# The last head pair's sums and store moved into the output projection, its weights and first rows loaded a pair earlier, the context keys' rotation given to GpSimd

### What is the reference?

```python
def _attn(xq, ctx, wq, wkv, wo, bo):
    q = _heads(xq @ wq)
    k, v = jnp.split(ctx @ wkv, 2, axis=-1)
    k, v = _heads(k), _heads(v)
    q, k = _rope(q, sq, cq), _rope(k, sk, ck)
    sim = jnp.einsum('bhnd,bhmd->bhnm', q, k) * DH ** (-0.5)
    a = jax.nn.softmax(sim, axis=-1)
    o = jnp.einsum('bhnm,bhmd->bhnd', a, v)
    return merged(o) @ wo + bo

attn_in = _adaln(x, cond, ln1...)
x = _attn(attn_in, attn_in, sa_wq, sa_wkv, sa_wo, sa_bo) + x
x = _attn(_adaln(x, cond, ln1...), _ln(context), ca_wq, ca_wkv, ca_wo, ca_bo) + x
x = gelu(_adaln(x, cond, ln2...) @ ff_w1 + ff_b1) @ ff_w2 + ff_b2 + x
```

### What does the change do?

Six things. (1) The last pair's chain (sums out, compact in, reciprocals, inverses out and spread, multiplication, store) leaves the self-attention block and is written into po: SP issues its DMAs between loads(0) and loads(5), DVE takes the reciprocals after the low half of group 1's second chunk and multiplies after group 2. The block waits for the store of the pair before the last alone. (2) po's weights, bias and first two chunks are loaded by SP in body(31), into an area that held the row tiles of queries and keys; po's loads(0) loads x_old alone. (3) The context keys' cosines and sum go from DVE to GpSimd. (4) low_rows for chunk t is issued by DVE in step 0 of body(t + 2), not in step 4 of body(t + 1). (5) first_low waits for both high halves, and low_qk(1) comes behind rope_add(1, 0). (6) Tiles of several blocks share one area (rows_area), with the same shapes and engines as before.

```diff
                     if t >= 0 and t + 1 < chunks:
                         load_x(t + 1)
+                    if t == PAIRS - 1:
+                        wait(s_lo, PAIRS - 1, 2)
+                        behind.load(sp)
+                        for c in range(2):
+                            sp.dma_start(keep.o_first[c], o_dram[c]).then_inc(keep.s_o[c], 16)
...
-                wait(s_store, PAIRS - 1, 1)
+                wait(s_store, PAIRS - 2, 1)
...
                         top(t, s, 0)
+                        if s == 0 and here("rows", t - 2):
+                            low_rows(t - 2)
...
-                        if s == 4 and here("rows", t - 1):
-                            low_rows(t - 1)
...
-                        if s == 7 and split(t + 3):
+                        if s == 7 and split(t + 3) and t >= -1:
                             low_qk(t + 3)
                         if s == 7 and real(t + 2) and t != -1:
                             rope_add(1, t + 2)
+                        if s == 7 and t == -2:
+                            low_qk(1)
...
                 def first_low(n):
-                    after(pool, s_hi, 0, n + 1)
+                    after(pool, s_hi, 0, 2)
...
-                loads(0)
+                if first:
+                    last, pair = keep.last, PAIRS - 1
+                    sp.dma_start(last.sums, keep.divisor[0:P:DH]).then_inc(last.s_sums.sem, 16)
+                    loads(0)
+                    after_sp(sp, last.s_sums, pair, 1, keep.s_carrier)
+                    sp.dma_start(keep.compact[:], last.by_head(last.sums)).then_inc(last.s_in.sem, 16)
+                    loads(1)
+                    after_sp(sp, last.s_recips, pair, 1, keep.s_carrier)
+                    sp.dma_start(last.by_head(last.inverses), keep.compact[:]).then_inc(last.s_inv.sem, 16)
+                    loads(2)
+                    after_sp(sp, last.s_inv, pair, 1, keep.s_carrier)
+                    for h in range(2):
+                        sp.dma_start(keep.divisor[h * DH:(h + 1) * DH], last.inverses[h].partition_broadcast(DH)) \
+                          .then_inc(last.s_spread.sem, 16)
+                    loads(3)
+                    after_sp(sp, last.s_norms, pair, 1, keep.s_carrier)
+                    sp.dma_start(pair_rows(o_chunks, pair // HP, pair % HP),
+                                 keep.o_last[:].rearrange("p (c n) -> p c n", n=CHUNK)).then_inc(last.s_stored.sem, 16)
+                    loads(4)
+                    loads(5)
+                    after_sp(sp, last.s_stored, pair, 1, keep.s_carrier)
...
+                if first:
+                    after(dve, keep.last.s_in, PAIRS - 1, 1)
+                    nc.vector.reciprocal(keep.compact[:], keep.compact[:]).then_inc(keep.last.s_recips.sem, 1)
+                    group(1)
+                    group(2)
+                    after(dve, keep.last.s_spread, PAIRS - 1, 2)
+                    nc.vector.tensor_tensor(keep.o_last[:], keep.o_last[:], keep.divisor[:], ALU.mult) \
+                      .then_inc(keep.last.s_norms.sem, 1)
```

More of the change, by code:

```diff
@@ L240, in phase_start @@
         s_gin, s_gmm, s_g, s_fold, s_id = (sem(f"setup_{n}") for n in ("in", "mm", "g", "f", "id"))
-        x_sb = two("x_first", [P, GT, D], F32)
+        x_sb = [keep.area[:, 4 + u].rearrange("p (j d) -> p j d", d=D) for u in range(2)]
         stats = sb("n1_stats", [P, GT, 6], F32)
@@ L362, in _ @@
                 pool.wait_ge(ahead.loaded, ahead.total)
-                sine(0)
-                sine(1)
+                for n in range(2):
+                    sine(n)
+                    cosine(n)
+                    rope(n)
             @block.tensor
@@ L545, in v_low @@
                                                 as_f32(v_target(r, par, h, 0)), ALU.subtract).then_inc(s_vlo.sem, 1)
[L547 to L558, removed]
                 statistics(0)
@@ L1262, in phase_self_attention @@
             c.start += more
+        class Last:
+            sums, inverses, by_head = sums_d, inv_d, sums_view
+            s_sums, s_in, s_recips, s_inv, s_spread, s_norms, s_stored = (s_sum_out, s_sum_in, s_recip, s_inv_out, s_inv_in, s_norm,
+                                                                          s_store)
+        keep.last = Last
 def project_weights(sb, sem, name, io, wo, bias):
@@ L1286, in phase_project @@
         w_lo = sb("w_lo", [P, HP, D], F32R)
-        o_raw = [sb(f"o_raw{c}", [P, HP, chunk], F32) for c in range(2)]
+        o_raw = keep.o_first
         o_hi = [sb(f"o_hi{c}", [P, HP, chunk], F32R) for c in range(2)]
         o_lo = [sb(f"o_lo{c}", [P, HP, chunk], F32R) for c in range(2)]
-        x_bias = sb("x_bias", [P, GT, D], F32)
+        x_bias = sb("x_bias", [P, GT, D], F32) if first else tokens(keep.divisor)
         x_old = sb("x_old", [P, GT, D], F32) if first else None
@@ L1295, in phase_project @@
         s_w_lo = sem(f"{name}_w_lo")
-        s_o = [Counter(sem(f"{name}_o{c}"), 1, 16) for c in range(2)]
+        s_o = [Counter(keep.s_o[c] if first else sem(f"{name}_o{c}"), 1, 16) for c in range(2)]
         s_xold = Counter(sem(f"{name}_xold"), 1, 16)
@@ L1433, in _, with group @@
                 low_half(1, 1)
-                with dve.Fori(1, GROUPS - 1) as g:
+                def group(g):
                     dve_normalised(nc, dve, ln, rows(g - 1), g - 1)
@@ L1441, in _ @@
                     dve_modulated_lo(nc, dve, ln, keep, g - 1)
+                if first:
[6 more added lines that the diff above has]
+                      .then_inc(keep.last.s_norms.sem, 1)
+                with dve.Fori(3 if first else 1, GROUPS - 1) as g:
+                    group(g)
                 last = GROUPS - 1
@@ L1461, in phase_cross_attention @@
         sin = sb("sin", [P, N], F32)
-        z = several("q_rows", 2, [P, N], F32)
-        z_swap = several("q_swapped", 2, [P, N], F32)
+        z, z_swap, o_sb = ([keep.area[:, n + u] for u in range(2)] for n in (0, 2, 4))
         q = several("q_rope", 4, [P, N], F32)
```

103 lines of the change are left out of this document (59 added, 44 removed).

### What did one profiled run look like?

One profiled execution on the slowest core, in us unless ns is written; L12 is line 12 of the kernel. 1 busy time (PEld: TensorE's weight loads), 2 busy tenths in 40 slices (PEclk: granted clock), 3 DMA queues, 4 the chain that ended last, 5 costly groups with the idle time before them and its releaser, 6 DMA issues. The chain is left out here.

```text
span 2331.0 us, 35084 instructions
## 1 busy us (share of the span) xinstructions
PE 2179.4 (93%) x13356; PEld 1447.6 (62%) x13356; DVE 1564.3 (67%) x1764; ACT 1122.7 (48%) x1155; POOL 1700.2 (73%) x767
## 2 busy tenths in 40 slices
PE   6699999999999999999999999997696999597998
PEld 4455555555555555555555555553695888597887
DVE  4578788777777666666666666671695999496322
ACT  3255554555455444544444444443343656345544
POOL 2388988888898889888988898897256999253111
PEclk9799999999999999999999999998898999798999
DMA  4311222122221121112111211111643454541000
GB/s 152 120 54 63 85 68 79 54 69 64 74 69 47 65 74 64 55 56 83 56 54 65 73 64 55 56 38 38 219 171 120 166 182 166 185 162 36 19 27 27
DMA packets 127800, 196.56 MB, mean 84 GB/s; under 512 B 36848, under 2 KB 91888, under 8 KB 123312
## 3 DMA queue, kind: packets, MB, share of 16 engines
q1 hardware_dynamic: 127664, 194.71, 24.6%
HBM read 95.57 MB, written 47.71 MB: 61 GB/s over the span
## 5 line engine op out<-in xcount | busy, mean ns | idle before, releaser
L1241 POOL TENSOR_TENSOR sums<-sums,probs 128x1024 f32<-128x1024 f32 x384 | 992.2, 2584 | 172.2 <-ACT probs L965 148.9
L1084 DVE TENSOR_REDUCE maxima<-tops 128x2 f32<-128x1024 f32 x505 | 618.9, 1225 | 420.5 <-PE tops L901 416.8
L965 ACT ACTIVATE probs<-scores 128x2048 f32<-128x2048 f32 x256 | 480.5, 1877 | 496.4 <-PE scores L922 476.1
L936 PE MATMUL o_ps<-probs,v_tokens 128*64 128x512 f32 x2048 | 493.3, 602 | 0.0
L936 PEld LDWEIGHTS o_ps<-probs,v_tokens 128*64 128x64 f32 x2048 | 129.9, 136 | 248.8 <-issue 248.3
L901 PE MATMUL tops<-k_hi,q_hi 64*128 64x512 f32 x1010 | 228.2, 448 | 11.3 <-DVE maxima L1084 9.4
L918 PE MATMUL scores<-q_hi,k_hi 64*128 64x512 f32 x1024 | 202.7, 392 | 1.8 <-DVE maxima L1084 1.3
L918 PE MATMUL scores<-q_hi,k_lo 64*128 64x512 f32 x1024 | 202.3, 391 | 0.0
L918 PE MATMUL scores<-q_lo,k_hi 64*128 64x512 f32 x1024 | 201.7, 390 | 0.0
L1236 POOL TENSOR_TENSOR sums<-probs 128x1024 f32<-128x1024 f32 x64 | 158.6, 2478 | 11.4 <-ACT probs L965 11.4
L922 PE MATMUL scores<-neg_max,fold_ones 64*128 64x512 f32 x1024 | 160.3, 390 | 0.0
(11 more groups left out here) (216 smaller groups left out, 4792.3 us busy)
## 6 DMA issues: line engine op xcount, KB each, us to landing
q_rotated<-q_rows SPq DMA_DIRECT2D x64, 256.0 KB, 2.3
k_rotated<-k_rows SPq DMA_DIRECT2D x64, 256.0 KB, 2.5
divisor<-inv_d SPq DMA_DIRECT2D x64, 256.0 KB, 3.8
o_self<-o_raw SPq DMA_DIRECT2D x32, 512.0 KB, 2.9
po_o_raw<-o_self SPq DMA_DIRECT2D x16, 1024.0 KB, 4.8
ca_q_swapped<-ca_q_rows SPq DMA_DIRECT2D x64, 256.0 KB, 2.3
o_cross<-ca_o_sb SPq DMA_DIRECT2D x32, 512.0 KB, 3.1
pc_o_raw<-o_cross SPq DMA_DIRECT2D x16, 1024.0 KB, 4.8
```

The source lines that it names most:

```text
L936: mm = nc.tensor.matmul(o_ps[head[h]], tokens[:, 2 * kp + j, dims], probs[s % 2][:, j, h], start=(s % 4 == 0 and j == 0), stop=(s % 4 == 3 ...
L965: nc.scalar.activation(probs[s % 2][:], scores[:], ACT.Exp, scale=SCALE).then_inc(s_exp.sem, 1)
L1084: nc.vector.tensor_reduce(maxima[:, qt // 4, j, :, qt % 4:qt % 4 + 1], scan_bank(p, n), AX.X, ALU.max) \
L1241: nc.gpsimd.tensor_tensor(sums[hf][:], sums[hf][:], probs[s % 2][:, j], ALU.add) \
```

### How fast was the old version?

| | us |
|---|---|
| median of three runs | 2338.8 |
| lowest, highest | 2332.1, 2343.4 |
| profiled execution, its own time | 2332.9 |
| its span, first to last instruction | 2331.0 |
| PE busy | 2179.4 |
| DVE, ACT, GpSimd busy | 1564.3, 1122.7, 1700.2 |

### What was predicted before the run?

PE was taken as the bound, busy 2179.4 of 2331.0 us, plus holes in its work. Terms -20.8 + 10.8 - 3.5 + 0 - 0.3 = -13.8, added to the median 2338.8, gave 2325.0; range 2311 to 2336.

### What happened to the run time?

Change in run time: -1.0%.

| | before | changed |
|---|---|---|
| median of 4 runs, us | 2338.55 (2332.1 to 2343.4) | 2316.77 (2314.2 to 2319.7) |
| ratio, 95% interval | | 0.9897 (0.9865 to 0.9930) |
| span of the profiled execution | 2331.0 | 2316.9 |
| last evacuation of sums | 1621.38 | 1613.39 |
| first product of po | 1649.71 | 1620.39 |

The change is 21.8 us faster by the medians and 14.1 by the spans; 13.8 was forecast as the sum, 2325.0 as the median. Where the time went is read at three places.

The account below looks back on a forecast made before the run.

Parts of the forecast that it names:

- Border, -20.8: Self-attention to po: chain leaves the block, weights load early, barrier 0.6; first product at 1628.95, gain 20.8 us (18.1 to 21.4).
- The waits in po, +10.8: In po, inverses' DMA and last store hold back group 2's and group 4's loads; PE waits plus clock cost 10.8 us.
- The stands: PE's idle time in po ahead of group 2's and group 4's first products, forecast as 2.9 and 5.7 us.
- the clock: In po, PE's lowered clock after the two waits: 0 to 1.7 us each, taken as 2.2 for both.
- Low rows, -3.5: Self-attention: leaving step 4 removes two gaps and half clock (-5.5), step 0 costs +2.0 over 8 of 12 pairs; together -3.5 us.
- Context keys, 0: End of the context keys' block: moving work to GpSimd changes nothing, since the DMA queue is full; 0 (-2.5 to +2.3) us.
- first pair, -0.3: Start of self-attention: the new order of low halves and keys' sum gains 0.3 us (-2.2 to +0.7).
- Hidden waits: Rival, chance 0.13: in po, quicker loads and PE's other work hide both waits; 10.8 us is kept, median 2314.2.
- A low clock for a whole chunk: Rival, chance 0.10: in po, half clock lasts a chunk after each stand, 12.4 us in place of 2.2; median 2335.2.
- a clock near 0.5 for over 4 us after a wait: Sign of being wrong: PE's clock in po staying near 0.5 for over 4 us after a gap.
- The early loads: Rival, chance 0.05: SP is held in body(31), weights land after the border, its gain falls by 7.0 us; median 2332.0.
- The low rows losing step 0: Rival, chance 0.08: in self-attention's step 0 low rows wait through another GpSimd addition, 31 to 52 us over 12 pairs; 2354 to 2375.

Follow-up runs that it names:

- second profile: The changed kernel run and profiled again with no edit; median 2312.6 (six runs), ratio to the kernel before 0.9948.
- the handicapped one: The changed kernel with low rows back in step 4 and a tiny DVE memset ahead of them; median 2330.6, against 2313.1 without the memset.
- second group: Four kernels run on one chip with the kernel before (median 2341.3): no early loads, keys' rope on DVE, first pair's old order, low rows alone moved.

### Why was the prediction right, and where it was not?

**Border, -20.8:** 21.3. The barrier was taken as 0.6 and is 0.35; the 6.95 from ACT's first work to PE's is 6.65.

**The waits in po, +10.8:** 14.3 in the first profile, 11.2 to 14.1 in the others with this list; of the second profile's, 11.7 go when the holds go. The stands were forecast as 2.9 (2.75 by the rows that it cites) and 5.7 and are 2.6 to 3.2 and 5.2 to 6.3, by the mechanism named. The term that was mis-sized is the clock: 2.2 for both, measured 1.5 + 2.4 behind the stands. At po's start the half clock lasts longer in the first profile than before, for 5.4 us instead of 2.9, which by the spacing of the products costs 1.1. The prediction held it to be paid alike, and the runs do not put this on the change: with the border of before it lasts for 5.5 in the kernel with the low rows alone, with the changed border for 3.1 in the handicapped one. It varies between executions.

**Low rows, -3.5:** -5.9 in the first profile. The +2.0 of cost in step 0 did not show: eight low rows took 0.68, and the four that waited (2.36) made no period longer. But the step fails in its ground. That the low rows are longer "always" where GpSimd is at work is not what the traces show: in the tie won above GpSimd waits, and the low rows take 0.68. And the two losses of the trace were taken as fixed. They differ from one execution to the other, 5.9 us in one profile of before and 14.7 in the other.

**The median.** Part of this may be why 2325.0 was 8 too high. The sum was added to a median that stood 5.9 above the profiled execution, as if that difference would stay; lost ties, of which no profile of the changed kernel shows one, are large enough for it, though no run shows how many the median execution loses. In the second group the low rows alone bring 14.5, and with the 8.0 of border and po that makes 22.5; the two kernels there that hold all of the change but one small part are 22.4 and 25.3 faster than before. That the bare sum, -13.8, meets the -14.1 of the two profiles is luck: its terms err on both sides, and the second profiles of the same two kernels lie 24.9 apart.

**Context keys, 0, and first pair, -0.3:** no run tells them from nothing. The 2.3 by which the first scores came sooner are within what unedited kernels vary by. The keys' last store was to stay within 2 us of its place; it is issued at 56.42 instead of 59.12 in the first profiles, and the block still ends only 0.6 sooner (65.48 instead of 66.12).

**Rivals.** Hidden waits are out (stands in every profile with the holds). A low clock for a whole chunk is out by its price, 12.4 against 1.5 + 2.4. But the prediction's own sign of being wrong, a clock near 0.5 for over 4 us after a wait, did come: behind the second stand it lasts for 4.6 in the first profile and 5.8 in the second. So the truth lies between forecast and rival, nearer to the forecast. The early loads came in time: the last was issued by 1597.2, 16 us ahead of the border. The low rows losing step 0 did not occur; the price given for it, 2354 to 2375, fits only if the 5.5 gained in step 4 are kept, where the sentence ahead of it leaves them out. The Trainium skill, "SBUF — State Buffer", section "Who interferes with whom", calls the port pair that DVE and GpSimd share "an exclusive lock". The traces agree: 2.39 us of addition are 2.3 us of waiting. Who wins a tie is open: rows 0.02 us apart went both ways.

What the change left on the table is the order of SP's list: the version with the chain one group later is faster than both kernels.

### What carries over to other kernels?

A small chain that leaves a barrier should be put into the next block's DMA list behind the loads that PE needs next, not ahead of them: SP's in-order list passed a wait on to everything behind it, and PE at its bound gave none of it back: 7.8 us of stands in the second profile, and half as much again in clock. When one profiled execution shows a rare loss, take a second profile before giving it a price: a loss that comes and goes belongs to the median, not to the place where it was seen.

### What did the runs show that was not expected?

Phase_start ends 4 to 5 us sooner in some executions than in others, whatever is edited (first projection at 60.9 to 61.5 in six profiles, 65.5 to 66.4 in the other eight). Groups of PE's instructions from 32 to 48 us, in two profiles of the changed kernel, the first and the second:

```profile
L415 PE MATMUL cx_k_ps<-cx_y_lo,cx_w_hi 128*128 128x256 f32 (+1 forms) x8 | 3.3, 414 | 0.0
```

```profile
L415 PE MATMUL cx_k_ps<-cx_y_lo,cx_w_hi 128*128 128x256 f32 (+1 forms) x8 | 2.4, 297 | 0.0
```

The same eight products take 414 ns in one and 297 in the other. In the first trace they go on at this pace from 24 to 40 us; in the second they change between 33 and 34, from 0.41 to 0.28 us. In all six profiles with the early start they change so, between 32 and 34 us, and in none of the eight others. The column of the granted clock reads 1.00 in these windows of both, so the level is read from the durations alone: in po products of this width take 0.41 where the column reads 0.50, and 0.28 where it reads 1.00. The Trainium skill, "TensorE: Matmul & The Clock Gate", section "What's actually happening", says that the number of products at the low clock varies from run to run of one kernel; read so, the traces agree. This is some 5 us of 2300, as much as several of the edits here were meant to bring.
